# One core, a two-stage attention model: the once-a-sequence work on a new schedule, and the FFN's first layer in three passes of rounded parts

## The chip, the cores and the metric

One Trainium2 chip, one NeuronCore. The metric is the device time of one execution in microseconds (us). Engines are named as in the profile: PE is TensorE (PEld its weight loads), DVE is VectorE, ACT is ScalarE, POOL is GpSimd, SP is SyncE, which here only issues DMAs.

## The reference

The input x is 8 sequences of 512 tokens of 128 channels, fp32. A first attention with 16 heads of 8 channels runs over each whole sequence; the change does not touch it. Its result x1 goes through six layers, each of this form:

```python
def attn_layer(x, Wqkv, qs, ksc, Wo):      # 16 heads of 64, window of 32
    q, k, v = split(x @ Wqkv)              # 128 -> 3 * 1024
    q = l2norm(q) * qs;  k = l2norm(k) * ksc     # l2norm: t / max(norm(t), 1e-12)
    q = q * cos * scale + rotate_half(q) * sin * scale
    k = k * cos / scale + rotate_half(k) * sin / scale
    return local_attention(q, k, v) @ Wo   # softmax over 33 keys in reach

def ffn_layer(x, g, bln, W1, b1, W2, b2):
    xn = (x - mu) / sqrt(var + 1e-5) * g + bln
    a, gate = split(xn @ W1 + b1)          # 128 -> 2 * 341
    return a * gelu(gate) @ W2 + b2        # exact gelu

for i in range(6):
    x = attn_layer(shift_tokens(x), ...) + x
    x = ffn_layer(shift_tokens(x), ...) + x    # shift: half of the channels from the token before
```

## The kernel before

The program has two blocks of engine programs. The first does the 16-head attention over whole sequences. The second does the six layers, and only it is changed. It works through 48 iterations, six layers of eight sequences. An iteration is 16 **steps** (`k` from 0 to 15): four tiles of 128 tokens (`t`), and in each of them four groups of heads (`c`). In one step each engine does a part of a software pipeline:

- PE multiplies one unit of 512 q or k columns of a coming tile (`project`, three passes of rounded fp32r parts into the PSUM bank `Q0`), makes the scores of the current step (`scores`, into `SB`, a mask matmul first), transposes a rotated unit (`transpose_unit`, into `TB`), in even steps multiplies 512 v columns (`project_v`, into `Q1`), in every fourth step multiplies by Wo (`YB`), transposes the probabilities of the step before (`PB`) and multiplies the ones before that by v (`OB`).
- ACT copies the unit from `Q0` into `raw` (`raw_copy`), makes 1/norm of the unit before it (`rsqrt`: a logarithm and an exponential), does the four exponentials of the step out of `SB`, copies v (`value_copy`), squares `raw` (`square`), copies the transposed probabilities (`prT`).
- DVE sums the squares (`norms`: a reduce into `ss`, a maximum with 1e-24 into `ssc`), takes the negative maximum of the scores (`nm`) and multiplies it by 1/norm (`nms`, the bias of the exponentials), copies the transposed unit into `qT` or `kT`, multiplies `raw` by the two rotary tables (`rope`: `rot` and `t2`), takes the reciprocal of the sums, copies `OB` into `oTb`.
- POOL adds the two halves of the rotation, scales every second unit by 1/norm, and scales the probabilities.

The exponentials of step k are ended by their fourth accumulator read; the next step's mask matmul waits for that, since `SB` stands once. Each engine's queue is written out by hand in `body(it)` and runs in that order; semaphores alone hold the engines together. PE's iterations are unrolled; ACT, DVE and POOL run iterations 1 to 46 as a hardware loop.

Between these steps lies the work that comes once a sequence: the FFN of the sequence before, the shifted and transposed input of the next one, and an eighth of the next layer's weights, split into rounded parts. All of it shares the PSUM bank `YB`. The FFN stands thus: at k = 3 the shifted input and its statistics, at k = 4 the normalization (two POOL operations, L742 and L745), at k = 5 its transpose and the scale by the layer's gain (`xnT`), at k = 7, 8, 9 the three pieces of the gate (`hidden`, one fp32 matmul each, which the trace shows as two passes), each evicted by DVE with its bias (L1214), after the exponentials of k = 9 the GELU with a table load ahead of it and one behind it (L1061 to L1063), at k = 11, 12, 13 the three pieces of the other half, each multiplied into the gate by DVE (L1221), at k = 15 the second layer (L947) and the addition to X (L1227). In DVE's queue these stand at the end of a step, behind `oTb`.

## Time and profile before

| | |
|---|---|
| median of 3 runs | 5433.24 us (5429.5 to 5438.38) |
| the profiled execution | 5440.47 us, its span 5438.7 us |
| PE busy | 4945.7 us (91%), 45920 matmuls |
| DVE busy | 4847.6 us (89%), 10385 instructions |
| ACT busy | 3964.4 us (73%) |
| POOL busy | 2752.9 us (51%) |
| mean granted clock of TensorE | 0.955 |

The busy shares are means over the two blocks. The first block ends some 1.2 ms into the span; the rows that matter are those of the second. Matmuls are pipelined, so PE's busy time there is not its work: start-to-start distances of matmuls that follow each other without a wait are. The granted clock has two levels here: 1.00 is 2.4 GHz, 0.50 is 1.2 GHz.

### The profile page before, as it was taken

The numbers are of one execution on the slowest core, as the hardware profiler recorded it, in microseconds if no ns is written. First come the engines' busy times: TensorE is split into PE (matmuls) and PEld (weight loads), VectorE is DVE, ScalarE is ACT, GpSimd is POOL, SyncE is SP. The second block draws the span as 40 slices with busy tenths as digits, with TensorE's granted clock in tenths as the row PEclk, the third lists the DMA queues.
The fourth block names the chain that finished last, engine by engine and source line by source line (L and its number), as shares of the span: only waits on it lengthen the run. The fifth ranks groups of instructions, "written<-read, shape, count | busy, mean of one in ns | idle before, by whom it ended". The sixth has DMA issues, their size and how long they took to land. (4 is left out here: it accounts for less than half of the span.)

```text
span 5438.7 us, 139457 instructions
## 1 busy us (share of the span) xinstructions
PE 4945.7 (91%) x45920; PEld 3491.5 (64%) x45920; DVE 4847.6 (89%) x10385; ACT 3964.4 (73%) x12306; POOL 2752.9 (51%) x2605
## 2 busy tenths in 40 slices
PE   7999999978999999999999999999999999998997
PEld 5666666656666666666666666666666666666665
DVE  7888888879999999999999999999999999999997
ACT  3444444448888888888888888888788888888885
POOL 5555555545555555555555555555555555555553
PEclk9999999989999999999999999999999999999998
DMA  1000000001111111111111111111111111111111
GB/s 44 3 3 3 3 3 3 3 25 43 41 40 41 40 46 43 35 46 40 49 40 41 40 38 51 35 46 40 41 40 49 40 38 43 35 50 40 41 38 52
DMA packets 106119, 188.94 MB, mean 35 GB/s; under 512 B 20064, under 2 KB 26976, under 8 KB 105056
## 3 DMA queue, kind: packets, MB, share of 16 engines
q1 hardware_dynamic: 105440, 180.50, 12.2%
q8 instruction: 351, 5.75, 0.4%
q14 instruction: 328, 2.69, 0.2%
HBM read 25.23 MB, written 4.19 MB: 5 GB/s over the span
## 5 line engine op out<-in xcount | busy, mean ns | idle before, releaser
L734 POOL TENSOR_TENSOR pr<-pr,rs 128x384 f32<-128x384 f32 x768 | 634.8, 827 | 1511.0 <-DVE rs L1182 1511.0
L1026 ACT ACTIVATE pr<-SB,nms,inv 128x96 f32<-128x96 f32 x3072 | 1280.9, 427 | 141.6 <-DVE nms L1173 75.0
L718 POOL TENSOR_TENSOR rot<-rot,t 128x512 f32<-128x512 f32 x768 | 998.3, 1300 | 7.7 <-DVE t L1134 7.7
L1132 DVE TENSOR_TENSOR rot<-raw,tab 128x512 f32<-128x512 f32 x768 | 684.9, 892 | 118.4 <-ACT raw L990 118.4
L780 PE MATMUL Q<-whi,xs_hi 128*128 128x512 f32 x1152 | 632.1, 549 | 138.8 <-DVE kT L1153 71.5
L723 POOL TENSOR_TENSOR rot<-rot,inv 128x512 f32<-128x512 f32 x384 | 400.7, 1043 | 547.0 <-ACT inv L1002 547.0
L1026 ACT ACTIVATION_READ_ACCUMULATOR pr<-SB,nms,inv 128x1 f32 x3072 | 611.3, 199 | 0.0
L1134 DVE TENSOR_TENSOR t<-raw,tab 128x512 f32<-128x512 f32 x768 | 564.6, 735 | 0.0
L824 PE MATMUL OB<-prT,v 96*64 96x64 f32 x12288 | 546.1, 233 | 0.6 <-ACT prT L1042 0.6
L796 PE MATMUL TB<-ident,rot 128*128 128x128 f32 x3072 | 539.7, 302 | 3.3 <-POOL rot L723 3.3
L1140 DVE TENSOR_REDUCE ss<-sq 128x8 f32<-128x512 f32 x768 | 518.8, 675 | 22.4 <-ACT sq L1008 21.5
L1000 ACT ACTIVATE lg<-ssc 128x8 f32<-128x8 f32 x768 | 161.1, 210 | 516.0 <-DVE ssc L1143 511.2
L824 PEld LDWEIGHTS OB<-prT,v 96*64 96x64 f32 x12288 | 437.8, 142 | 151.0 <-issue 150.4
L346 PE MATMUL OB<-probsT,vg 128*128 128x512 f32 x1024 | 525.6, 596 | 0.0
L887 PE MATMUL PB<-ident,pr 128*96 128x128 f32 x3072 | 489.0, 284 | 26.6 <-ACT prT L1042 17.0
L990 ACT COPY raw<-Q 128x512 f32<-128x512 f32 x768 | 453.4, 590 | 74.1 <-PE Q L782 73.1
L1008 ACT ACTIVATE sq<-raw 128x512 f32<-128x512 f32 x768 | 493.1, 642 | 7.2 <-DVE ss L1140 7.2
L782 PE MATMUL Q<-wlo,xs_hi 128*128 128x512 f32 x1152 | 467.6, 406 | 0.0
L781 PE MATMUL Q<-whi,xs_lo 128*128 128x512 f32 x1152 | 467.4, 406 | 0.0
L802 PE MATMUL SB<-mask_b,ident_b 128*128 128x192 bf16 x1536 | 270.8, 260 | 206.5 <-ACT pr L1026 206.1
L810 PE MATMUL SB<-kT,qT 64*64 64x96 f32 x12288 | 452.3, 265 | 0.0
L1042 ACT COPY prT<-PB 96x512 f32<-96x512 f32 x768 | 443.5, 577 | 1.8 <-PE PB L887 1.6
(139 smaller groups left out, 11229.6 us busy)
## 6 DMA issues: line engine op xcount, KB each, us to landing
v<-vt SPq DMA_DIRECT2D x384, 192.0 KB, 2.5
v<-vt SPq DMA_DIRECT2D x384, 128.0 KB, 2.4
v<-vt SPq DMA_DIRECT2D x288, 64.0 KB, 1.9
stage<-in_next SPq DMA_DIRECT2D x47, 224.0 KB, 2.6
v<-vz SPq DMA_DIRECT2D x96, 64.0 KB, 1.9
fw<-in_fw SPq DMA_DIRECT2D x6, 537.0 KB, 3.6
wo<-in_wo SPq DMA_DIRECT2D x6, 512.0 KB, 4.4
x_scratch<-x1s SPq DMA_DIRECT2D x8, 256.0 KB, 2.0
```

What stands on the lines that cost most here:

```text
L346: pe.matmul(OB[:, :], vg[:, h % 2, j, :], probsT[:, h % 2, j, :], start=(h == 0 and j == 0), stop=(h == -1 and j == TILES - 1)).then_inc(s ...
L718: pool.tensor_tensor(rot[:, c, :], rot[:, c, :], t2[:, c % 2, :], ALU.add).then_inc(S["rot0"], 1)
L734: pool.tensor_tensor(pr[:, k % 2, :, :], pr[:, k % 2, :, :], rs[:, k % 2, :].unsqueeze(2).to_broadcast([P, 4, KEYS]), ALU.mult).then_inc(S ...
L780: pe.matmul(dst, hi, whi[:, cols], start=True, stop=False)
L796: last = pe.transpose(TB[:, j * P:(j + 1) * P], rot[:, c, j * P:(j + 1) * P], ident[:, :])
L824: last = pe.matmul(OB[rows, j * P + qb * QB:j * P + (qb + 1) * QB], v[:, t % 2, qb, lo:lo + HD], prT[:, ring, unit * P + 64 * qb:unit * P ...
L887: last_mm = pe.transpose(PB[0:KEYS, unit * P:(unit + 1) * P], pr[:, (k + 1) % 2, unit, :], ident[:, :])
L1008: nc.scalar.activation(sq[:, :], raw[:, c % 2, :], ACT.Square).then_inc(S["sq"], 1)
L1026: nc.scalar.activation(pr[:, k % 2, unit, :], SH[:, h, j * KEYS:(j + 1) * KEYS], ACT.Exp, bias=nms[:, k % 2, unit:unit + 1], scale=inv[:, ...
L1132: dve.tensor_tensor(rot[:, c, :].rearrange("p (h e) -> p h e", e=HD), heads, cos.to_broadcast([P, 8, HD]), ALU.mult)
L1134: dve.tensor_tensor(t2[:, c % 2, :].rearrange("p (h w e) -> p h w e", w=2, e=HD // 2), halves, sin.to_broadcast([P, 8, HD]).rearrange("p h ...
L1140: dve.tensor_reduce(ss[:, c, :], sq[:, :].rearrange("p (h e) -> p h e", e=HD), AX_X, ALU.add).then_inc(S["ss0"], 1)
```

## The change

All of it is in the second block.

1. `raw` is gone. `project` writes its units by turns into `Q0` and `Q1`; ACT squares them straight from PSUM, and `rope` reads them there. `project_v` still writes `Q1`, so the projection of an odd step waits until ACT has copied v (`vev`), and `project_v` waits for `rope`.
2. 1/norm is made for two units at a time, in even steps, by three ACT operations (a Relu with a bias takes the place of DVE's maximum, then logarithm and exponential), ahead of the exponentials. The negative maximum of the scores is written into two spare columns of `SB` instead of `nm`.
3. The once-a-sequence work is on other steps: transposes at k = 4, gate pieces at 5, 6, 7, the other half at 9, 10, 11, second layer at 12, addition at 13. DVE does its part of these, and the split of the coming weights (k = 2, 3, 5), in `between`, that is behind `norms` and ahead of the maximum. ACT loads the GELU table at the end of step 8, and the GELU stands ahead of the exponentials of step 9. The copies of the shifted input are on steps 13 and 14.
4. The normalization is four DVE operations (subtract and multiply in one) instead of two of POOL.
5. The FFN's first layer is three fp32r passes: ACT rounds `xnT` into `xn_hi`, DVE subtracts it into `xn_lo`, and POOL splits W1 once a layer into `w1_hi` and `w1_lo`.
6. ACT, DVE and POOL are unrolled like PE.

In the diff, `...` marks what is left out.

```diff
-                    exact_product(Q0[:, :], xsT, WINDOW + t * P, P, parity, lo).then_inc(S["qk"], 1)
+                    exact_product((Q0, Q1)[c % 2][:, :], xsT, WINDOW + t * P, P, parity, lo).then_inc(S["qk"], 1)
...
-                    pe.matmul(YB[0:m, :], fw[:, first_col + lo:first_col + lo + m], xnT[:, :], start=True,
+                    cols = slice(first_col + lo, first_col + lo + m)
+                    pe.matmul(YB[0:m, :], w1_p[0][:, cols], xn_p[0][:, :], start=True, stop=False)
+                    pe.matmul(YB[0:m, :], w1_p[0][:, cols], xn_p[1][:, :], start=False, stop=False)
+                    pe.matmul(YB[0:m, :], w1_p[1][:, cols], xn_p[0][:, :], start=False,
                               stop=True).then_inc(done, (4, 4, 8)[i])
...
-                            pe.wait_ge(S["raw"], n)
+                            at_least(pe, S["rope"], n - 1)
+                            if c % 2:
+                                pe.wait_ge(S["vev"], 8 * it + 3 + k // 2)
                             project(n, tt, c, parity, xsT)
...
                         if front and c % 2 == 0:
-                            pe.wait_ge(S["vev"], 8 * it + 2 + k // 2)
+                            pe.wait_ge(S["rope"], n)
                             project_v(tt, c // 2, parity, xsT)
...
-                        elif k == 5:
+                        elif k == 4:
                             pe.wait_ge(S["xn"], base)
...
-                        elif k in (7, 8, 9):
-                            i = k - 7
+                        elif k in (5, 6, 7):
+                            i = k - 5
+                            if i == 0:
+                                pe.wait_ge(S["w1l"], layer_of(it - 1) + 1)
+                                pe.wait_ge(S["xnl"], base)
...
+                        elif k in (9, 10, 11):
+                            i = k - 9
...
-                def rsqrt(n, t, c):
+                def rsqrt(n, t, half):
...
+                    u = slice(2 * half, 2 * half + 2)
                     act.wait_ge(S["ss"], n + 1)
+                    nc.scalar.activation(ssc[:, u, :], ss[:, u, :], ACT.Relu, bias=low[:, :],
+                                         scale=1.0).then_inc(S["over"], 2)
+                    act.wait_ge(S["over"], n + 1)
+                    nc.scalar.activation(lg[:, u, :], ssc[:, u, :], ACT.Ln, bias=low_scaled[:, :],
+                                         scale=NORM_SCALE).then_inc(S["lg"], 2)
...
+                        if k % 2 == 0 and not tail and not (last and k > 12):
+                            rsqrt(n - 1, (k + 3) // 4, (0 if k % 4 == 2 else 1))
...
+                        elif k == 9 and not first:
+                            m = HCH[2][1]
+                            act.wait_ge(S["ge"], base)
+                            nc.scalar.activation(gel[:, 0:2, :], gel[:, 0:2, :], ACT.Gelu).then_inc(S["act"], 8)
+                            nc.scalar.activation(gel[0:m, 2, :], gel[0:m, 2, :], ACT.Gelu).then_inc(S["act"], 8)
+                            nc.scalar.preload_act_table_set(EXP_LN)
...
+                        if k == 8 and not first:
+                            nc.scalar.preload_act_table_set(GELU)
...
+                def between(it, k, base, first, ends):
+                    if k == 2 and not ends:
+                        split_high(it)
+                    elif k == 3 and not ends:
+                        split_table(it)
+                    elif k == 5 and not ends:
+                        split_low(it)
...
                             norms(n - 1, (k + 3) % 4)
+                        between(it, k, base, first, tail or last)
...
+                        if k == 5 and not first:
+                            dve.wait_ge(S["xnh"], base)
+                            dve.tensor_tensor(xn_p[1][:, :], xnT[:, :], xn_p[0][:, :],
+                                              ALU.subtract).then_inc(S["xnl"], 16)
+                        elif k == 4 and not first:
+                            dve.wait_ge(ln_f[3], base)
+                            for j in range(TILES):
+                                dve.tensor_scalar(xs[:, j, :], xs[:, j, :], mv[:, j, 0:1], rstd[:, j:j + 1],
+                                                  ALU.subtract, ALU.mult).then_inc(S["xn"], 4)
```

Where instructions stand, at the places that the working below turns on. ACT around the GELU, before (`pr<-SB` are a step's exponentials, `prT` the copy of the transposed probabilities, `lg` and `inv` the two parts of 1/norm):

```order
L1026 ACTIVATE pr,sums_b<-SB,nms,inv 128x96 x4
L1008 ACTIVATE sq<-raw 128x512
L1042 COPY prT<-PB 96x512
L1061 ACT_TABLE_LOAD
L1061 ACTIVATE gel<-gel 128x1024
L1062 ACTIVATE gel<-gel 85x512
L1063 ACT_TABLE_LOAD
L988 REGISTER_ALU
L990 COPY raw<-Q 128x512
L1000 ACTIVATE lg<-ssc 128x8
L1002 ACTIVATE inv<-lg,log_scale 128x8
L1026 ACTIVATE pr,sums_b<-SB,nms,inv 128x96 x4
```

And now, with the even step behind it:

```order
L1054 ACTIVATE pr,sums_b<-SB,nms,inv 128x96 x4
L1000 COPY vt<-Q 128x512
L1069 COPY prT<-PB 96x512
L1073 ACT_TABLE_LOAD
L1018 ACTIVATE sq<-Q 128x512
L1043 ACTIVATE gel<-gel 128x1024
L1044 ACTIVATE gel<-gel 85x512
L1045 ACT_TABLE_LOAD
L1054 ACTIVATE pr,sums_b<-SB,nms,inv 128x96 x4
L1069 COPY prT<-PB 96x512
L1018 ACTIVATE sq<-Q 128x512
L1006 ACTIVATE ssc<-ss,low 128x16
```

The GELU stays between the exponentials of two steps, one step earlier; its table load has moved ahead of the square, the copies of `raw` are gone, and 1/norm comes in every second step with three operations.

DVE where it evicts the first gate piece, before (`ss` and `ssc` are `norms`, `nm` the maximum of the scores):

```order
L1182 RECIPROCAL rs<-sums_b 128x4
L1191 COPY oTb<-OB 128x256
L1213 REGISTER_ALU
L1214 TENSOR_SCALAR gel<-YB,fw 128x512
L1140 TENSOR_REDUCE ss<-sq 128x8
L1143 TENSOR_TENSOR ssc<-ss,least 128x8
L1166 TENSOR_REDUCE nm<-SB 128x4
L1173 TENSOR_TENSOR nms<-nm,inv 128x4
```

And now:

```order
L1144 TENSOR_TENSOR t<-Q,tab 128x512
L1221 TENSOR_TENSOR xn_lo<-xnT,xn_hi 128x512
L1230 RECIPROCAL rs<-sums_b 128x4
L1239 COPY oTb<-OB 128x256
L1150 TENSOR_REDUCE ss<-sq 128x8
L1177 TENSOR_SCALAR gel<-YB,fw 128x512
L1205 TENSOR_REDUCE SB<-SB 128x2x2
L1212 TENSOR_TENSOR nms<-SB,inv 128x4
```

The eviction has moved behind the reduce, `ssc` has left the engine, and the subtraction for `xn_lo` has come in ahead of the reciprocal.

PE at the end of the sixth step of an iteration (k = 6, where Wo is multiplied) and on to the next scores, before:

```order
L880 MATMUL YB<-wo,oTb 128x128 x8
L887 MATMUL PB<-ident,pr 96x128 x4
L824 MATMUL OB<-prT,v 64x64 x8
L780 MATMUL Q<-whi,xs_hi 128x512
L781 MATMUL Q<-whi,xs_lo 128x512
L782 MATMUL Q<-wlo,xs_hi 128x512
L802 MATMUL SB<-mask_b,ident_b 128x192 x2
```

And now:

```order
L895 MATMUL YB<-wo,oTb 128x128 x8
L902 MATMUL PB<-ident,pr 96x128 x4
L830 MATMUL OB<-prT,v 64x64 x8
L840 MATMUL YB<-xn_hi,w_hi 128x512
L841 MATMUL YB<-xn_lo,w_hi 128x512
L842 MATMUL YB<-xn_hi,w_lo 128x512
L786 MATMUL Q<-whi,xs_hi 128x512
L787 MATMUL Q<-whi,xs_lo 128x512
L788 MATMUL Q<-wlo,xs_hi 128x512
L808 MATMUL SB<-mask_b,ident_b 128x192 x2
```

A gate piece of three passes now stands between the longest step of PE and the next projection; before, the three pieces followed steps without Wo.

## Rows read from the trace of the kernel before

**Rows 1.** Stretches: us, busy us (count) of PE, PEld, DVE, ACT, POOL; PEclk, DMA.

```profile
3040.10:3127.39 87.29, 80.88 (x857) 58.95 (x856) 80.53 (x170) 71.48 (x229) 44.40 (x44) 0.92 0.15 40
3059.28:3061.24 1.96, 0.00 (x1) 0.00 (x1) 1.96 (x4) 1.83 (x10) 1.04 (x1) 0.89 0.00 0
3061.24:3067.66 6.42, 6.42 (x50) 4.70 (x50) 6.35 (x14) 5.57 (x19) 4.42 (x5) 0.50 0.24 61
```

**Rows 2.** Timeline of DVE: start us, us, engine, line, operation, shapes.

```profile
3077.24 0.18 DVE L1182 RECIPROCAL rs<-sums_b 128x4 f32<-128x4 f32 x1
3077.33 0.39 DVE L1191 COPY oTb<-OB 128x256 f32<-128x256 f32 x1
3077.64 0.74 DVE L1214 TENSOR_SCALAR gel<-YB,fw 128x512 f32<-128x512 f32 x1
3078.30 0.67 DVE L1140 TENSOR_REDUCE ss<-sq 128x8 f32<-128x512 f32 x1
3079.01 0.58 DVE L1143 TENSOR_TENSOR ssc<-ss,least 128x8 f32<-128x8 f32 x1
3079.52 0.54 DVE L1166 TENSOR_REDUCE nm<-SB 128x4 f32<-128x384 f32 x1
3080.10 0.16 DVE L1173 TENSOR_TENSOR nms<-nm,inv 128x4 f32<-128x4 f32 x1
...
3080.78 1.11 DVE L1132 TENSOR_TENSOR rot<-raw,tab 128x512 f32<-128x512 f32 x1
...
3085.92 0.68 DVE L1132 TENSOR_TENSOR rot<-raw,tab 128x512 f32<-128x512 f32 x1
```

**Rows 3.** Timeline of POOL, beside rows 2.

```profile
3078.28 1.29 POOL L718 TENSOR_TENSOR rot<-rot,t 128x512 f32<-128x512 f32 x1
3080.30 1.04 POOL L723 TENSOR_TENSOR rot<-rot,inv 128x512 f32<-128x512 f32 x1 [0.73 <-ACT inv L1002]
```

**Rows 4.** Timeline of ACT: steps' last accumulator reads, a first exponential, a value copy.

```profile
3077.00 0.21 ACT L1026 ACTIVATION_READ_ACCUMULATOR pr<-SB,nms,inv 128x1 f32 x1
...
3080.30 0.43 ACT L1026 ACTIVATE pr<-SB,nms,inv 128x96 f32<-128x96 f32 x1
...
3081.85 0.21 ACT L1026 ACTIVATION_READ_ACCUMULATOR pr<-SB,nms,inv 128x1 f32 x1
3081.94 0.59 ACT L995 COPY vt<-Q 128x512 f32<-128x512 f32 x1
```

**Rows 5.** Timeline of PE, one step with Wo, to the next step's mask.

```profile
3067.66 0.34 PE L802 MATMUL SB<-mask_b,ident_b 128*128 128x192 bf16 x2
3067.93 0.56 PE L810 MATMUL SB<-kT,qT 64*64 64x96 f32 x16
...
3069.61 1.95 PE L880 MATMUL YB<-wo,oTb 128*128 128x128 f32 x16
3071.39 0.60 PE L887 MATMUL PB<-ident,pr 128*96 128x128 f32 x4
...
3072.53 0.50 PE L780 MATMUL Q<-whi,xs_hi 128*128 128x512 f32 x1
...
3073.35 0.34 PE L802 MATMUL SB<-mask_b,ident_b 128*128 128x192 bf16 x2
```

**Rows 6.** Groups by line, whole span: count, busy us, mean ns, idle before, releasers.

```profile
L1143 DVE TENSOR_TENSOR ssc<-ss,least 128x8 f32<-128x8 f32 x768 | 419.7, 546 | 26.5
L1097 DVE TENSOR_TENSOR xs_lo<-YB,xs_hi 64x512 fp32r<-64x512 f32 x48 | 32.8, 683 | 1.5
L1002 ACT ACTIVATE inv<-lg,log_scale 128x8 f32<-128x8 f32 x768 | 231.1, 301 | 25.1
L1061 ACT ACT_TABLE_LOAD x48 | 61.6, 1283 | 14.6 <-DVE gel L1214 14.6
L1061 ACT ACTIVATE gel<-gel 128x1024 f32<-128x1024 f32 x48 | 50.8, 1059 | 0.5
L947 PE MATMUL YB<-fw,gel 128*128 128x128 f32 (+1 forms) x1152 | 143.3, 281 | 0.9 <-DVE gel L1221 0.9
```

More of the change, by code:

```diff
@@ L52 @@
 EXP_LN = "natural_log_exp_and_others"
+GELU = "gelu_and_others"
 NORM_SCALE = 2.0 ** 16
+NORM_FLOOR = 1.0e-24
 def at_least(eng, sem, value):
@@ L576, in build @@
             "xin fx fxa xlo xs1 "
-            "qk raw sq ss0 ss lg rsq nms "
+            "qk sq ss over lg rsq nms "
             "rope rot0 rot tr tev "
@@ L760, in _ @@
                 body(0, first=True)
-                with pool.Fori(1, ITERS - 1) as it:
+                for it in range(1, ITERS - 1):
                     body(it)
@@ L983, in copy_xs @@
                     at_least(act, S["vm"], base // 2 + 8)
-                    for part in range(2):
+                    for part in parts:
                         nc.scalar.copy(xs1[part][:, :], xs0[part][:, :]).then_inc(S["xs1"], 8)
-                def raw_copy(n, c):
-                    act.wait_ge(S["qk"], n + 1)
-                    at_least(act, S["rope"], n - 1)
-                    nc.scalar.copy(raw[:, c % 2, :], Q0[:, :]).then_inc(S["raw"], 1)
                 def value_copy(it, t, half):
@@ L1016, in body @@
                         if front:
-                            raw_copy(n, c)
-                        if not tail and not (last and k > 12):
-                            rsqrt(n - 1, (k + 3) // 4, (k + 3) % 4)
+                            square(n, c)
+                        if k % 2 == 0 and not tail and not (last and k > 12):
+                            rsqrt(n - 1, (k + 3) // 4, (0 if k % 4 == 2 else 1))
+                        if k == 4 and not first:
+                            layernorm_rstd(nc, mv, eps, log_var, rstd, ln_f[1], ln_f[2], ln_f[3], base - 16, 16)
+                        elif k == 5 and not first:
+                            act.wait_ge(S["xnt"], base)
+                            act.wait_ge(S["fw"], 16 * (layer_of(it - 1) + 1))
+                            nc.scalar.activation(xnT[:, :], YB[:, :], ACT.Identity, bias=fw[:, FW_G + 1:FW_G + 2],
+                                                 scale=fw[:, FW_G:FW_G + 1]).then_inc(S["xnT"], 16)
+                            act.wait_ge(S["xnT"], base)
+                            nc.scalar.copy(xn_p[0][:, :], xnT[:, :]).then_inc(S["xnh"], 16)
+                        elif k == 9 and not first:
[4 more added lines that the diff above has]
+                            nc.scalar.preload_act_table_set(EXP_LN)
+                        elif k in (13, 14) and not tail and not last:
+                            copy_xs(base, (k - 13,))
                         if not tail:
@@ L1031, in body @@
                                                      ).then_inc(S["exp"], 1)
-                        if k == 4 and not first:
-                            layernorm_rstd(nc, mv, eps, log_var, rstd, ln_f[1], ln_f[2], ln_f[3], base - 16, 16)
-                        if front:
-                            if c % 2 == 0:
-                                value_copy(it, t + 1, c // 2)
-                            square(n, c)
+                        if k == 3 and not first:
+                            act.wait_ge(S["xr"], base)
+                            xa = X[:, bass.ds(TILES * ((it - 1) % BATCH), TILES), :]
+                            nc.scalar.copy(xs[:, :, 0:DIM // 2], xa[:, :, 0:DIM // 2]).then_inc(S["xf"], 16)
+                        if front and c % 2 == 0:
+                            value_copy(it, t + 1, c // 2)
                         if not (first and k == 0) and not (tail and k > 0):
@@ L1194, in body @@
                             shifted_low(base)
[L1195 to L1203 removed]
+                        if k == 3 and not first:
                             dve.wait_ge(S["sh"], base)
@@ L1263, in _ @@
                 body(0, first=True)
-                with dve.Fori(1, ITERS - 1) as it:
+                for it in range(1, ITERS - 1):
                     body(it)
```

203 lines of the change are left out of this document (87 added, 116 removed).

## The prediction

> **What bounds the kernel now.** I read the stretches first: one iteration, from the mask of its first step to the next iteration's, takes 87.29 us, and DVE is busy for 80.53 of them, ACT for 71.48, POOL for 44.40 [rows 1]. PE's 80.88 there is pipelined; its own work I count from starts. A step with Wo holds 4.87 us of it, from the mask at 3067.66 to the next projection at 3072.53, of which Wo itself, to the transposes at 3071.39, is 1.78; a projection is 0.82 [rows 5]. The same step without Wo is 4.87 - 1.78 = 3.09, and an odd step, which has no v projection (0.78, nearly the same three passes), 2.3. With the FFN that makes some 74 us per iteration. So DVE bounds most steps, and the reader is to see why in its timeline: the maximum with 1e-24 (`ssc`, 8 columns) takes 0.58 and in the mean 546 ns, 768 times, while `nms` with 4 columns takes 0.16 [rows 2, 6]. In that step POOL works from 3078.28 to 3079.57, and `ssc` ends at 3079.59 [rows 2, 3]; `rot` takes 1.11 where POOL's second operation is beside it and 0.68 where not [rows 2, 3]. DVE thus loses time to POOL on top of its own work. Two more things cost: PE stands still for 1.96 us ahead of the mask at 3061.24, and the next 6.42 us have a granted clock of 0.50, the lower level of 1.2 GHz [rows 1]. The iteration's mean of 0.92 makes it 0.08 x 87.29 / 0.5 = 14 us in all at that level.
>
> **The change part by part.** I work out each step as the time from the end E of one step's exponentials to that of the next, by what comes after what in the new queues. From the rows: E is the end of the last accumulator read, 3077.21, and the next 3082.06, so that step took 4.85; the reciprocal starts 0.03 after E; 0.09 later `oTb`, 0.31 later the next operation; a reduce has a pitch of 0.6 to 0.67; an eviction 0.66; maximum to `nms` 0.58; `nms` to the first exponential 0.20; the four exponentials to E 1.76 [rows 2, 4]. I let the mask come 0.05 after E when PE is free (an estimate, as for the reciprocal); the scores end 0.83 after the mask's start [rows 5], and I let the maximum start at 0.90.
>
> *Off DVE.* 16 `ssc` at 0.546 are 8.7 us; eight `rot` that read PSUM instead of `raw`, at 0.68 instead of 1.11, would be 3.4, if the wait for POOL goes with the operand; four normalizations of 128 columns add at most 4 x 0.39 (that is `oTb`, twice as wide), `xn_lo` 0.68 as L1097 [rows 2, 6]. DVE comes to about 80.5 - 11 = 69.5 and is the bound no longer. The sixteen copies of `raw` leave ACT too. What is late next is the ring of one step, through PE, DVE and ACT.
>
> *Odd steps.* The projection now writes `Q1`, and waits until v has been copied out of it in the step before. That copy stands behind the exponentials: it starts 0.11 before E and takes 0.59 [rows 4], so with 0.15 for the handing over (an estimate) PE projects from E + 0.63, and behind it in PE's queue stand the mask and the scores, for which everyone waits. Mask at 0.63 + 0.82 = 1.45, maximum 2.35, `nms` 2.93, exponentials 3.13, E again at 4.9. That is k = 1 and 15; k = 3 gets 5.0, since Wo ahead of it delays PE a little.
>
> *Even steps.* No projection waits there, but 1/norm does: `ss` from 0.43 to 1.10, then three ACT operations that depend on each other, at 0.30 each by L1002 [rows 6] (bounds: 0.2, as `nms` on DVE, to 0.4, for another queue turn), `nms` at about 2.1, exponentials 2.33, E at 4.1: k = 0. With a gate eviction or product between `ss` and the maximum: 0.43 + 0.60 + 0.66 + 0.58 + 0.20 + 1.75 = 4.2 for k = 8, 10, 12. An odd and an even step make 9.0, eight pairs 72, where the bound before was sixteen steps of 4.85 or more, 77.6. So 5.4 us per iteration come free; the FFN's new places take them back:
>
> - k = 2: the two `xlo` subtractions (0.68 each) at the end of k = 1 push `ss`, and the weight split stands ahead of the maximum: 5.3.
> - k = 4: statistics at the end of k = 3, the variance's logarithm and exponential in ACT ahead of the step's exponentials: 6.4.
> - k = 5: DVE normalizes behind `rope` of k = 4, so that the four operations end about 1.1 after E. The transposes, `xnT` and `xn_hi` (0.6 each) follow, all ahead of the exponentials in ACT's queue, and the next projection stands behind the transposes in PE's. PE has nothing to do for some 2.8 us. 5.3 at full clock; I take the pause as the one of 1.96 us [rows 1], after which the clock was 0.50, and so 6.2.
> - k = 6: `xn_lo` comes behind `rope` again, the gate piece waits for it, and project and mask wait behind the piece: 5.8, 0.4 of it clock.
> - k = 7: the step with Wo (4.87), a gate piece, and the projection (0.82 each, three passes as in a projection; the two fp32 passes that they replace took about as much) bring the mask to 6.5 after the one before it, and E with it: 6.5.
> - k = 9: ACT alone: v copy and `prT` 0.59 and 0.58, table 1.28, square 0.5, GELU 1.06 and about 0.6 for its short part, table 1.28, exponentials 1.75 [rows 4, 6], less what runs into each other: 7.4. It was one step later before and 8.1 long; the table load that moved ahead of the square gains little, since everything stands in the same queue.
> - k = 11: Wo, another piece and the projection give 5.7; after PE's wait of k = 9 I add 1.5 for the clock: 7.2.
> - k = 13: the second layer, 143.3 / 48 = 3.0 us of records per iteration [rows 6], about 2.7 by starts, stands behind 3.09 us of k = 12: 6.4.
> - k = 14: a copy of the shifted input ahead of the exponentials: 4.7.
>
> By fours: 4.1 + 4.9 + 5.3 + 5.0 = 19.3; 6.4 + 6.2 + 5.8 + 6.5 = 24.9; 4.2 + 7.4 + 4.2 + 7.2 = 23.0; 4.2 + 6.4 + 4.7 + 4.9 = 20.2. Together 87.4, against 87.29.
>
> *The rest at nothing.* POOL splits W1 six times in all and loses the two normalizations; it is idle for half of an iteration [rows 1], and the split would cost its own 2 us a time, 12 in all, if it were not. Three engines become straight code; more instructions are fetched, which nothing here prices: between 0 and, if every iteration paid one step's slack of 0.5 us, +24. SP's waits (the chunk, the coming weights behind the second layer) come earlier or stay within the sequence, and nothing but its own transfers queues behind them.
>
> *A rule against the change.* In rows 6, L1097 reads PSUM and SBUF, 512 columns, in 683 ns; `rot` of before, from SBUF alone, takes 0.68 [rows 2]: no price for PSUM at this size. The Trainium skill (VectorE: DVE Perf Modes, "The TRN2 errata") states 120 fixed cycles for a PSUM source against 58 for SBUF. By that, an estimate from the page, `nms`, which now reads PSUM, would take 65 ns more, in a place where every step waits, some +49 us; by the row, nothing. I go by the row.
>
> **The sum.** 47 iterations x 0.1 = +5. The first has no FFN: 72 and some 2 for the weights against 77.6, -3. 5440.5 + 5 - 3 = 5442, and less 7.2 for what the profiled execution is above the median, 5435.
>
> **The rivals.**
>
> R1, PE keeps its clock. For it: PE's pause at k = 5 is cut up by the transposes, and at k = 9 it has the first other piece to do. Against it: 1.96 us were enough before [rows 1]. Then 0.9 (k = 5), 0.4 (k = 6) and 1.5 (k = 11) are not paid: 48 x -2.8 = -134, 5300.
>
> R2, slower: the half clock outlasts the step. The place is the two steps with Wo that follow the pauses, k = 6 and 10. They hold 4.87 us of PE work and PE bounds what follows; from the point where the lower clock reaches into Wo, each us of it costs half a us that nothing covers. The row has 6.42 us for one stretch [rows 1], 3.2 lost, 6.4 for two, of which about 1.5 lies in slack ahead of E: 4.9 instead of my 2.8. 48 x 2.1 = +100, 5535. For it: 14 us per iteration were low before. Against it: no wait of the new order is longer than before at k = 10.
>
> R3, the change does not do what it says: DVE waits for POOL with a PSUM operand as it did without. `rot` then stays at 1.11, DVE at 73 us, still under the ring, except in the steps where `xn` and `xn_lo` stand behind `rope`: 2 x 0.43 x 48 = +41, 5476. The same chance stands for a PSUM operand that makes `nms` itself longer. By the Trainium skill's page above, with its 65 ns, that would be 5484.
>
> **How the numbers follow.** Forecast 0.50, R1 0.25, R2 0.20, R3 0.05. The forecast's own errors are those of 16 hand-made steps: 0.1 us in each ring is 1.6 us per iteration, so +-65: 5370 to 5500. About 0.2%, 11 us, is what a measurement of this kernel can tell from no change; of the forecast's 0.50 that leaves 0.13 within it, 0.17 under it, 0.20 over it. Faster 0.17 + 0.25 = 0.42, same 0.13, slower 0.20 + 0.20 + 0.05 = 0.45. The range goes from R1 to R2, 5295 to 5540, and leaves out about 0.1 at each end.
>
> **What the profile of the changed kernel would show.** DVE under 72 us per iteration, `nms` at 0.16 to 0.2, and most of PE's idle time ahead of the projection and the mask. Odd steps: the mask 1.45 after E, released by `vt`. Even steps: `nms` released by `inv`. The long steps are k = 9, 11, 7, 13, 4, 5; PEclk is 0.50 behind k = 5 and k = 9. Wrong would be: a ring well off 4.1 and 4.9, by an operation with PSUM operands that is not as long as the rows say; DVE still busy for 80 us; transposes of k = 4 that start before E; or a clock of 1.00 throughout.

## The result and the profile after

| | before | after |
|---|---|---|
| median, us | 5435.81 (4 runs, 5429.5 to 5438.64) | 5350.55 (4 runs, 5348.98 to 5354.64) |
| ratio to before | | 0.9846 (95%: 0.9829 to 0.9863) |
| profiled span, us | 5438.7 | 5347.0 |
| mean iteration, us | 87.22 | 85.28 |
| granted clock | 0.955 | 0.969 |

The changed kernel is 1.5% faster. The forecast was no change; the time lies in the range, but the direction was missed. From the ends of the exponentials the 91.7 us between the two spans split into 1.1 up to the first of them, 6.9 in the rest of the first iteration, 47 x 1.94 = 91.4 in the others, and 7.6 lost again in the tail (57.98 instead of 50.34 after the last exponentials).

A stand is a time in which PE has nothing to run; a low stretch is one at a granted clock of 0.50. Stretches of the kernel after; the columns are those of [rows 1]. First a whole iteration, then PE's stand ahead of the transposes (that of k = 5) and the low stretch of that iteration, then its stand ahead of the mask of k = 10 and what follows.

```profile
2988.80:3074.32 85.52, 75.12 (x862) 57.89 (x863) 69.23 (x159) 63.46 (x206) 42.28 (x41) 0.98 0.16 41
3097.01:3099.85 2.84, 0.00 (x1) 0.00 (x0) 2.84 (x9) 2.66 (x13) 1.04 (x1) 1.00 0.01 3
3105.22:3108.63 3.41, 3.38 (x12) 2.20 (x16) 1.63 (x3) 0.57 (x2) 2.06 (x2) 0.50 0.00 0
3127.77:3129.75 1.98, 0.00 (x0) 0.00 (x1) 0.02 (x1) 1.97 (x10) 0.00 (x0) 1.00 0.00 0
3129.75:3137.00 7.25, 7.25 (x86) 5.85 (x87) 6.21 (x14) 5.12 (x16) 5.19 (x5) 1.00 0.13 29
```

DVE is busy for 69.23 us instead of 80.53 [rows 1], as forecast (69.5), and no longer the bound. The low stretch starts 5.4 us behind the stand of 2.84, where a second stand, of 1.73 ahead of the gate piece, ends. The reader is to see the last line: behind a stand of 1.98 us, as long as the one in [rows 1], PE goes on at 1.00.

Timeline of DVE after, an even step with a gate eviction, the counterpart of [rows 2]:

```profile
3118.11 0.18 DVE L1230 RECIPROCAL rs<-sums_b 128x4 f32<-128x4 f32 x1
3118.20 0.39 DVE L1239 COPY oTb<-OB 128x256 f32<-128x256 f32 x1
3118.51 0.67 DVE L1150 TENSOR_REDUCE ss<-sq 128x8 f32<-128x512 f32 x1
3119.11 0.74 DVE L1177 TENSOR_SCALAR gel<-YB,fw 85x512 f32<-85x512 f32 x1
3119.76 0.55 DVE L1205 TENSOR_REDUCE SB<-SB 128x4 f32<-128x384 f32 x1
3120.35 0.16 DVE L1212 TENSOR_TENSOR nms<-SB,inv 128x4 f32<-128x4 f32 x1
```

`ssc` is gone, the eviction stands in its place, and `nms`, now with an operand in PSUM, still takes 0.16. The group by line (the columns are those of [rows 6]) shows `rot` at its unblocked length in the mean of 768 steps; the longest takes 692 ns, and 335 of them start while POOL is in an operation:

```profile
L1142 DVE TENSOR_TENSOR rot<-Q,tab 128x512 f32<-128x512 f32 x768 | 522.4, 680 | 6.5 <-ACT sq L1018 6.5
```

Timeline of ACT after, 1/norm in a step k = 0, and the matching `nms` of DVE (E of the step before is 3074.26):

```profile
3075.47 0.31 ACT L1006 ACTIVATE ssc<-ss,low 128x16 f32<-128x16 f32 x1 [0.25 <-DVE ss L1150]
3075.87 0.31 ACT L1009 ACTIVATE lg<-ssc,low_scaled 128x16 f32<-128x16 f32 x1
3076.27 0.31 ACT L1012 ACTIVATE inv<-lg,log_scale 128x16 f32<-128x16 f32 x1
3076.49 0.41 ACT L1054 ACTIVATE pr<-SB,nms,inv 128x96 f32<-128x96 f32 x1
```

```profile
3075.89 0.16 DVE L1212 TENSOR_TENSOR nms<-SB,inv 128x4 f32<-128x4 f32 x1
```

`nms` is over 0.44 before the first exponential. The even step is held by ACT's own queue, since the three operations stand ahead of the exponentials; `nms` does not wait for them, though the prediction had it so.

Timeline of ACT after, from the v copy of k = 8 to the exponentials of k = 9:

```profile
3122.19 0.59 ACT L1000 COPY vt<-Q 128x512 f32<-128x512 f32 x1
3122.66 0.59 ACT L1069 COPY prT<-PB 96x512 f32<-96x512 f32 x1
3123.27 1.28 ACT L1073 ACT_TABLE_LOAD   x1
3124.56 0.60 ACT L1018 ACTIVATE sq<-Q 128x512 f32<-128x512 f32 x1
3125.05 1.05 ACT L1043 ACTIVATE gel<-gel 128x1024 f32<-128x1024 f32 x1
3126.00 0.62 ACT L1044 ACTIVATE gel<-gel 85x512 f32<-85x512 f32 x1
3126.64 1.28 ACT L1045 ACT_TABLE_LOAD   x1
3127.94 0.43 ACT L1054 ACTIVATE pr<-SB,nms,inv 128x96 f32<-128x96 f32 x1
```

Timeline of PE after: its waits of k = 5, 6, 9 and 10, from two iterations, with what ended them in brackets:

```profile
3014.69 0.66 PE L931 MATMUL YB<-ident,xs 128*128 128x128 f32 x4 [3.18 <-DVE xs L1226]
...
3020.08 0.47 PE L840 MATMUL YB<-xn_hi,w_hi 128*128 128x512 f32 x1 [1.73 <-DVE xn_lo L1221]
...
3122.93 0.47 PE L786 MATMUL Q<-whi,xs_hi 128*128 128x512 f32 x1 [1.28 <-ACT vt L1000]
...
3129.75 0.34 PE L808 MATMUL SB<-mask_b,ident_b 128*128 128x192 bf16 x2 [1.98 <-ACT pr L1054]
```

These are the four waits that the prediction named. Step by step, from E to E in us, means over 47 iterations (k = 5 and 6 trade places, so their sum counts); the last two columns are experiments below:

| k | before | forecast | after | e_fill2 | g_best |
|---|---|---|---|---|---|
| 0 | 5.40 | 4.1 | 3.98 | 3.98 | 4.46 |
| 1 | 5.24 | 4.9 | 4.85 | 4.85 | 3.81 |
| 2 | 5.21 | 5.3 | 5.41 | 5.41 | 5.25 |
| 3 | 5.33 | 5.0 | 5.02 | 5.02 | 4.98 |
| 4 | 6.01 | 6.4 | 6.22 | 6.22 | 5.82 |
| 5 + 6 | 10.86 | 12.0 | 12.14 | 10.47 | 9.49 |
| 7 | 5.20 | 6.5 | 6.38 | 6.38 | 5.52 |
| 8 | 4.84 | 4.2 | 4.24 | 4.24 | 4.24 |
| 9 | 5.14 | 7.4 | 7.38 | 7.39 | 7.40 |
| 10 | 8.11 | 4.2 | 4.23 | 4.24 | 4.24 |
| 11 | 5.14 | 7.2 | 5.69 | 5.65 | 5.83 |
| 12 | 5.15 | 4.2 | 4.23 | 4.23 | 4.23 |
| 13 | 5.62 | 6.4 | 6.17 | 6.17 | 6.32 |
| 14 | 4.82 | 4.7 | 4.49 | 4.49 | 4.11 |
| 15 | 5.12 | 4.9 | 4.83 | 4.83 | 5.05 |
| sum | 87.22 | 87.4 | 85.28 | 83.58 | 80.75 |

One step is off by 1.5 us, k = 11; the others by up to 0.23.

### The profile page after: what moved, and what is told of

Read it like the earlier page. It is cut to its first block and busy times, and to the rows that moved or that the text cites. A ratio compares the mean times of both kernels' runs of the same rounds, so it can differ in the third digit from the quotient of the medians.

```text
span 5347.0 us, 133134 instructions
## 1 busy us (share of the span) xinstructions
PE 4750.4 (89%) x46208; PEld 3503.1 (66%) x46208; DVE 4303.7 (80%) x9857; ACT 3594.2 (67%) x11205; POOL 2666.1 (50%) x2522
## 3 DMA queue, kind: packets, MB, share of 16 engines
HBM read 25.23 MB, written 4.19 MB: 6 GB/s over the span
## 5 line engine op out<-in xcount | busy, mean ns | idle before, releaser
L1018 ACT ACTIVATE sq<-Q 128x512 f32<-128x512 f32 x768 | 459.6, 598 | 493.9 <-PE Q L788 478.1
L1205 DVE TENSOR_REDUCE SB<-SB 128x4 f32<-128x384 f32 x768 | 429.8, 560 | 356.2 <-PE SB L816 356.2
L786 PE MATMUL Q<-whi,xs_hi 128*128 128x512 f32 x1152 | 545.4, 473 | 159.7 <-ACT vt L1000 148.5
L830 PE MATMUL OB<-prT,v 96*64 96x64 f32 x12288 | 532.7, 230 | 0.6 <-issue 0.6
L1142 DVE TENSOR_TENSOR rot<-Q,tab 128x512 f32<-128x512 f32 x768 | 522.4, 680 | 6.5 <-ACT sq L1018 6.5
L1144 DVE TENSOR_TENSOR t<-Q,tab 128x512 f32<-128x512 f32 x768 | 521.7, 679 | 0.0
L802 PE MATMUL TB<-ident,rot 128*128 128x128 f32 x3072 | 517.5, 292 | 1.6 <-POOL rot L726 1.6
L902 PE MATMUL PB<-ident,pr 128*96 128x128 f32 x3072 | 473.6, 278 | 2.5 <-POOL pr L737 2.5
L405 ACT ACTIVATE probsA<-SB,nmx 128x512 f32<-128x512 f32 x256 | 176.2, 688 | 345.6 <-DVE nmx L529 321.4
L802 PEld LDWEIGHTS TB<-ident,rot 128*128 128x128 f32 x3072 | 331.0, 144 | 96.9 <-issue 10.4
```

The costliest lines, as they stand in the source:

```text
L786: pe.matmul(dst, hi, whi[:, cols], start=True, stop=False)
L802: last = pe.transpose(TB[:, j * P:(j + 1) * P], rot[:, c, j * P:(j + 1) * P], ident[:, :])
L830: last = pe.matmul(OB[rows, j * P + qb * QB:j * P + (qb + 1) * QB], v[:, t % 2, qb, lo:lo + HD], prT[:, ring, unit * P + 64 * qb:unit * P ...
L902: last_mm = pe.transpose(PB[0:KEYS, unit * P:(unit + 1) * P], pr[:, (k + 1) % 2, unit, :], ident[:, :])
L1142: dve.tensor_tensor(rot[:, c, :].rearrange("p (h e) -> p h e", e=HD), heads, cos.to_broadcast([P, 8, HD]), ALU.mult)
L1144: dve.tensor_tensor(t2[:, c % 2, :].rearrange("p (h w e) -> p h w e", w=2, e=HD // 2), halves, sin.to_broadcast([P, 8, HD]).rearrange("p h ...
```

## The experiments

All ratios are to the kernel before, measured on the same chip as the experiment; the changed kernel stands at 0.9846. Steps and low stretches are read from the profiled execution of each, over the 47 iterations behind the first.

**The clock, with PE's stands of k = 5 and 6 filled.** Theory: the half clock comes of PE's stands, and costs where PE is on the path. Rival: it costs nothing.

```diff
-                            pe.wait_ge(S["xn"], base)
                             pe.wait_ge(S["xsd"], base)
+                            for j in range(16):
+                                pe.transpose(YB[:, (j % 4) * P:(j % 4 + 1) * P], ident[:, :], ident[:, :])
+                            pe.wait_ge(S["xn"], base)
...
+                                pe.wait_ge(S["xnT"], base)
+                                for j in range(8):
+                                    pe.transpose(YB[:, (j % 4) * P:(j % 4 + 1) * P], ident[:, :], ident[:, :])
                                 pe.wait_ge(S["xnl"], base)
```

> Edit: PE fills its two waits around the normalization with idle transposes of the identity into YB (16 ahead of the wait for xn at k = 4, 8 ahead of the wait for xn_lo at k = 5); nothing else. Theory 1 (the clock falls because PE stands still there, 2.83 and 1.07 to 1.73 us in the trace of after, and the half clock lies on PE's path in k = 5 and 6): granted clock 1.00 in nearly all iterations, k = 5 and 6 together 11.3 instead of 12.14 us, 47 x -0.85 = -40, 5310 us. Rival (the clock there costs nothing, since the wait for xn and xn_lo sets the steps): 5350, same within 10.

Measured: 5346.55 us, ratio 0.9827 (0.9811 to 0.9844), which cannot be told from the changed kernel. Yet k = 5 and 6 fell from 12.14 to 10.46, more than expected, and k = 11 rose from 5.69 to 7.01. The windows of e_fill behind the stand of k = 10, which is as long as in the changed kernel, 1.98 us, show why:

```profile
3130.90:3132.45 1.55, 1.53 (x24) 1.21 (x25) 1.55 (x4) 1.23 (x3) 1.30 (x2) 1.00 0.00 0
3132.45:3135.86 3.41, 3.41 (x16) 3.21 (x15) 2.79 (x7) 2.85 (x11) 2.27 (x3) 0.50 0.00 0
```

In the changed kernel 47 low stretches start in k = 4 to 6, in 46 of the 47 iterations, and one in k = 10, in the one iteration that is left; in e_fill none in k = 4 to 6 and 40 in k = 10. The low clock went from one stand to the other and took the gain back.

**All stands filled.** The edit adds to e_fill, ahead of the mask of k = 10:

```diff
+                        if k == 10 and not tail and not first:
+                            pe.wait_ge(S["tev"], n - 2)
+                            for j in range(14):
+                                pe.transpose(TB[:, (j % 4) * P:(j % 4 + 1) * P], ident[:, :], ident[:, :])
                         if not tail:
                             at_least(pe, S["exp"], 4 * (base + k))
```

> Edit: the idle transposes of e_fill, and 14 more into TB between the projection and the mask of k = 10, where PE stands 1.98 us while ACT does the GELU. In e_fill the half clock left k = 5 and 6 (5.82 to 5.25 and 6.32 to 5.22) but came behind k = 10 in 40 of 47 iterations (k = 11 from 5.69 to 7.01). Theory (one of the two stands is always followed by the half clock, whichever is not filled; with both filled none is): k = 11 back at 5.66, 47 x -1.35 = -63 against e_fill, ratio to before 0.971, about 5280 us. Rival (what decides lies elsewhere; the low stretch moves on to the stands of k = 1, 3 or 9, 0.8 to 1.3 us, or stays): same as e_fill, 0.982.

Measured: 5270.74 us, ratio 0.9693 (0.9677 to 0.9709); k = 11 is 5.65. An iteration of e_fill2, in the columns of [rows 1]:

```profile
2955.40:3039.31 83.91, 78.02 (x900) 60.66 (x900) 69.16 (x159) 63.36 (x206) 42.32 (x41) 1.00 0.16 42
```

The clock stays at 1.00, at the price of some 38 idle transposes. The theory holds; the low clock still cost the changed kernel 1.7 us an iteration, all of it in k = 5 and 6.

**Only the stand of k = 10 filled** (the edit above alone).

> The changed kernel with the fill at k = 10 only. If the clock falls behind one of the two stands whichever is left: nothing changes, the half clock stays behind k = 5, ratio 0.985 as without the fill. If a stand of k = 10 held the clock of k = 5 down or up: k = 5 and 6 move by more than 0.3.

Measured: 5348.8 us, ratio 0.9831 (0.9815 to 0.9847), the same as without. 48 low stretches stay in k = 4 to 6, which take 12.12 us. So the clock of k = 5 and 6 does not depend on the stand of k = 10, while that of k = 10 fell in 40 iterations instead of one once the stands of k = 5 and 6 were filled.

**A longer stand at k = 10**, by one more GELU on ACT, whose result is not used.

```diff
+                            nc.scalar.activation(scr[:, :], fw[:, 0:2 * HID], ACT.Gelu)
                             nc.scalar.activation(gel[:, 0:2, :], gel[:, 0:2, :], ACT.Gelu).then_inc(S["act"], 8)
```

> Edit: one more GELU of 682 columns ahead of the real one at k = 9, into a scratch tensor; its result is not used. It lengthens ACT's chain and PE's stand ahead of the mask of k = 10 from 1.98 to about 2.75 us. Theory 1a (k = 11 kept its full clock only because PE's stand was short enough; at the length of the one at k = 5 the clock falls after it): k = 9 +0.75, k = 11 from 5.7 to 7.2, 47 x 2.25 = +106, 5456 us. Rival 1b (what PE did before the stand decides, not its length): k = 9 +0.75 alone, +35, 5386 us.

Measured: 5374.5 us, ratio 0.9872 (0.9853 to 0.9892). k = 9 takes 8.05 (+0.67); 11 low stretches start in k = 9 and 10, and k = 11 is 6.04 in the mean; k = 5 and 6 fell by 0.63 at the same time, with low stretches there in 41 iterations instead of 46. That is nearer to 1b: with 0.7 us more, the stand still mostly goes without a fall. Length alone does not decide.

**The same stands filled in the kernel before.** Did the change gain by the clock? The edit puts the same idle transposes into TB ahead of the mask of k = 5 (14), and of the projection and the mask of k = 11 (7 each).

> The kernel before with idle transposes into TB where PE stands: 14 ahead of the mask of k = 5 (1.96 us), 7 each ahead of the projection and the mask of k = 11 (1.16 and 1.07). Theory (DVE bounds the steps of before, so its low clock cost little: the means of k = 3, 5, 12, 13 over their shortest times, 0.2 + 0.1 + 0.3 + 0.2): clock near 1.00, at most -0.8 an iteration, ratio 0.993 to 1.000. Rival (the clock is what the change gained): ratio near 0.985.

Measured: 5426.65 us, ratio 0.9977 (0.9966 to 0.9988), clock 0.989 instead of 0.955. At these places the low clock cost the kernel before 0.3 us an iteration, nearly all of it in k = 12; that it cost so little fits DVE as the bound. The change's gain is not the clock's; under the new schedule the low clock costs more, 1.7.

**The GELU back behind the exponentials of k = 9.**

> Edit: the GELU and its two table loads back behind the exponentials and prT of k = 9, as before; all else new. Ring theory: k = 9 falls from 7.38 to 4.85; k = 10 has prT 0.58, table 1.28, GELU 1.67, table 1.28, square 0.5, 1/norm 0.9, nms and exponentials 2.0 in one chain, 8.2 instead of 4.23; together +1.4, 47 x 1.4 = +68, 5418 us; with a half clock after PE's longer stand up to 5490. Rival (the same ACT work at another place of the same queue, no difference): 5350.

The edit moves the block of the GELU below `prT` of k = 9, with the GELU table's load ahead of it. Measured: 5386.87 us, ratio 0.9904 (0.9887 to 0.992). k = 9 is 4.86 and k = 10 7.92: together 12.78 against 11.62, +1.16 where +1.4 was expected. The chain is the one foreseen, and a half clock came behind it in only 4 iterations. The whole iteration got longer by 0.76 alone, since k = 5 and 6 (-0.26) and k = 11 (-0.22) had less of the low clock.

**The normalization back on POOL.** The edit puts the two POOL operations of the kernel before back, and takes DVE's four away.

> Edit: the normalization back on POOL, two operations of 1.15 and 1.04 behind the scaling of the probabilities of k = 4; all else new. Ring theory: xn then comes 3.2 us after E instead of about 0.1, the transposes, xnT, xn_hi and the exponentials of k = 5 wait for it: k = 5 from 5.8 to about 8.6 and a longer stand of PE, 47 x +2.9 = +136, ratio 1.010, slower than before. Rival (POOL's two operations are hidden as they were before, and the step stays DVE's): 0.985.

Measured: 5574.81 us, ratio 1.0257 (1.0239 to 1.0274), slower than before. k = 5 takes 9.93 instead of 5.82. POOL and PE of e_pooln in that step:

```profile
3109.26 1.41 POOL L744 TENSOR_TENSOR xs<-xs,mv 128x512 f32<-128x512 f32 x1
3110.81 1.04 POOL L747 TENSOR_TENSOR xs<-xs,rstd 128x512 f32<-128x512 f32 x1
```

```profile
3111.90 1.11 PE L939 MATMUL YB<-ident,xs 128*128 128x128 f32 x4 [6.36 <-POOL xs L747]
```

PE stands for 6.36 us, and its four transposes then take 1.11, where those of the changed kernel's rows above take 0.66; over the 6.80 us from there the mean granted clock is 0.55. The step got longer by 4.1 and not 2.9: `xn` comes 3.65 after E in the mean and not 3.2 (POOL's first operation takes 1.39 in the mean where 1.15 was taken), and the half clock behind the stand was not in the sum. The transposes at k = 4 need the normalization on DVE.

**The maximum with 1e-24 back on DVE.**

```diff
-                    act.wait_ge(S["ss"], n + 1)
-                    nc.scalar.activation(ssc[:, u, :], ss[:, u, :], ACT.Relu, bias=low[:, :],
-                                         scale=1.0).then_inc(S["over"], 2)
...
+                    if c % 2:
+                        dve.wait_ge(S["ss"], n + 1)
+                        dve.tensor_tensor(ssc[:, c - 1:c + 1, :], ss[:, c - 1:c + 1, :], least[:, :, :],
+                                          ALU.max).then_inc(S["over"], 2)
```

> Edit: the maximum with 1e-24 back on DVE, for two units at a time in even steps (128 x 16), in place of ACT's Relu. If DVE still waits for POOL there as it did before (0.55 of 0.17): even steps k = 0, 4, 14 +0.25, and k = 2, 6, 8, 10, 12, where the FFN's operation stands behind it on DVE, +0.5: +2.5 to 3, ratio 1.009. If it does not (0.17): between -0.1 and +0.2 in each even step, ratio 0.984 to 0.988.

Measured: 5581.93 us, ratio 1.0263 (1.0246 to 1.028), slower than before: 90.05 us an iteration, k = 8, 10 and 12 at 5.51 instead of 4.23. The iteration got longer by 4.8 where 2.5 to 3 was expected; these three steps alone by 1.27 each and not 0.5. The group by line, and the operation beside POOL's, in e_dvemax:

```profile
L1152 DVE TENSOR_TENSOR ssc<-ss,least 128x16 f32<-128x16 f32 x384 | 353.0, 919 | 40.8 <-DVE ss L1148 0.9
```

```profile
3051.76 1.17 DVE L1152 TENSOR_TENSOR ssc<-ss,least 128x16 f32<-128x16 f32 x1
```

```profile
3051.62 1.28 POOL L722 TENSOR_TENSOR rot<-rot,t 128x512 f32<-128x512 f32 x1
```

16 columns take 0.92 us in the mean; this one ends at 3052.93, when POOL's does (3052.90). So it goes throughout: 295 of the 384 meet a POOL operation and take 1.14 in the mean, nearly all ending 30 to 34 ns behind it, and the other 89 take 0.18. In the kernel before 616 of 768 `ssc` end 22 to 27 ns behind a POOL operation, and the other 152 take 0.17. This wait, not the instruction, is what left DVE with the change. The Trainium skill (GPSIMD Engine Reference, "Specifications") names contention with DVE instructions that have two SBUF inputs; by that rule, the trace agrees: `ssc` has two, `rot` of [rows 2] had two and took 1.11, and `rot` after has one in PSUM and takes 0.68 in every step.

**ACT and DVE as hardware loops again.**

> Edit: ACT and DVE run iterations 1 to 46 as a hardware loop again (POOL stays unrolled). My working put straight code at 0 to +24 us for fetching. Theory (fetching is hidden, and the loop costs register operations that are hidden as well): 0.985, within 0.002. Rival (the straight code is part of the gain, since waits against registers and the branch stand in the rings): slower by 0.5 us or more an iteration, 0.989 or above.

Measured: 5379.89 us, ratio 0.9892 (0.9876 to 0.9909): the rival. k = 0 takes 4.63 instead of 3.98 and k = 1 5.06 instead of 4.85; k = 11 has 0.36 more, with 12 low stretches in k = 10. The group of the squares in e_fori has a wait on issue that the changed kernel has not:

```profile
L1018 ACT ACTIVATE sq<-Q 128x512 f32<-128x512 f32 x768 | 459.4, 598 | 516.8 <-PE Q L788 457.7 <-issue 26.3 <-DVE ss L1150 18.6
```

These 26.3 us all lie at k = 0, the loop's turn, but on 25 turns. Seen from E, the square of k = 0 starts 1.41 us behind it in the mean of 45 turns, 0.35 in the changed kernel: 40 of the turns have 1.04 to 1.47, and every eighth, at iterations 9, 17, 25, 33 and 41, has 2.21 to 3.55. The Trainium skill (Runtime: NRT & Kernel Launch, "Instruction fetch mechanics") says that a taken branch whose target is not among the loaded pages makes the engine wait until that page is fetched; the stall at k = 0 alone fits that. Why every eighth is longer is not shown. k = 5 and 6 fell by 0.63 with fewer low stretches, so the iteration as a whole got longer by 0.6.

**The FFN's first layer back to one fp32 matmul a piece**, with xn_hi, xn_lo and the split of W1 gone.

> Edit: the FFN's first layer back to one fp32 matmul a piece from xnT and fw; xn_hi, xn_lo and the split of W1 are gone; the rest of the new schedule stays. Ring theory: the first gate piece no longer waits for rope and xn_lo of k = 5, so the mask of k = 6 comes 0.2 (full clock) to 2 us (half clock) after E instead of 2.9 on average; 47 x -0.9 to -2.6, about -60, 5290 us (5230 to 5310). Rival (three passes are what saves PE time, 0.80 against 0.83 a piece and more at half clock; the wait is hidden): 5350 to 5360.

Measured: 5337.62 us, ratio 0.9805 (0.9789 to 0.9821), a third of what was expected. k = 5 and 6 fell to 11.06, but 10 low stretches came up in k = 10, in iterations that also have one in k = 4 to 6, and k = 11 rose to 6.16. With the stands filled it can be read clean:

> On e_fill2. Edit: the FFN's first layer back to one fp32 matmul a piece; xn_hi, xn_lo and the W1 split are gone, and with them the fill ahead of xn_lo. Ring theory (with a full clock): the mask of k = 6 comes 0.2 after E instead of 1.76, k = 6 is 4.3 to 4.5 and k = 7 6.4: about -1.0 to -1.5, ratio 0.953 to 0.958. Rival (three passes are shorter on PE and pay for the wait): 0.969 or above.

Measured: 5221.35 us, ratio 0.9605 (0.9589 to 0.9621), 82.45 us: k = 5 is 4.85 and k = 6 4.24, against 10.47 for both; k = 11 and 13 have 0.15 to 0.17 more, since an fp32 piece is longer on PE: from its start to the second pass of the projection behind it 1.19 us, and 1.03 with three passes. So the three passes cost this schedule 1.1 us an iteration: what they save on PE is less than the wait for `xn_lo` behind `rope`.

**Two operations for 1/norm** (the Relu left out, its floor kept in the logarithm's bias), on e_fill2.

> On e_fill2 (all three stands of PE filled; ratio 0.969, 83.58 us an iteration). Edit: 1/norm by two ACT operations instead of three; the Relu is left out, and its floor stays in the logarithm's bias. Ring theory: the even steps in which 1/norm is late (k = 0, 4, 14) lose 0.33 each, those with an FFN operation of DVE (k = 8, 10, 12) and the odd ones nothing: -1.0, ratio 0.960. Rival (the maximum and nms set the even steps, as nms starts 1.62 after E): nothing, 0.969.

Measured: 5238.94 us, ratio 0.9632 (0.9616 to 0.9648). k = 0, 4 and 14 got shorter by 0.40 each and k = 2 by 0.10; k = 5 gave 0.40 of k = 4 back (5.64), and k = 15 0.23. The iteration got shorter by 0.64 and not 1.0. So 1/norm does hold those even steps, 0.4 per operation, which is the pitch in ACT's rows above.

**v copied ahead of the exponentials in k = 0, 2, 8, 14**, on e_fill2.

> On e_fill2. Edit: ACT copies v ahead of the exponentials in k = 0, 2, 8, 14 instead of behind them. Ring theory of odd steps (projection waits for the v copy, mask 1.40 after E): in k = 1, 3, 15 the mask comes 0.05 after E and the steps fall from 4.85 to about 3.65; k = 9 loses 0.5 of ACT's chain; k = 0 gains 0.45, k = 8 0.2, k = 2 and 14 under 0.1. Together -3.3, ratio 0.940. Rival (DVE, busy 69 us, bounds two steps together at 8.6): only -0.2 to -0.5 a pair, ratio 0.960 to 0.966.

Measured: 5262.98 us, ratio 0.9674 (0.9658 to 0.969): a gain of 0.16 us an iteration, less than even the rival had. The mask of k = 1, 3 and 9 comes 0.05 to 0.08 after E, as expected, and k = 1 (3.81), 15 (4.19) and 9 (6.91) get shorter, but k = 3 stays at 5.00, and the four even steps pay 0.45 to 0.57, about the copy's length, which now stands in ACT's queue ahead of their exponentials. The ring of odd steps is the one described; when it is shortened, another bound lies close behind it. In k = 3 that is again DVE's wait for POOL, in an operation with both inputs in SBUF that the change put ahead of the maximum:

```profile
3055.37 1.27 POOL L721 TENSOR_TENSOR rot<-rot,t 128x512 f32<-128x512 f32 x1
3055.54 1.24 DVE L1129 TENSOR_TENSOR tab<-ctab,stage 128x128 f32<-128x128 f32 x1
```

This table product ends 0.14 behind POOL's operation. It takes 1.24 or more in 46 of its 47 executions, and 0.28 in the other.

**All together**, with the second and third gate piece at k = 7 and 8, where none follows Wo; then with v copied early in k = 0 alone.

> All together: the fills at k = 4 and 10, the fp32 first layer, v copied early in four steps, 1/norm in two operations, and the second and third gate piece moved from k = 6, 7 to k = 7, 8, so that none follows Wo (k = 7 loses 0.8). If the parts add: 83.58 - 1.2 - 0.8 - 3.3 - 0.3 = 78.0 us, 48 x -5.6 = -268 against e_fill2, ratio 0.920. If PE or DVE becomes the bound: 80 to 81, ratio 0.94 to 0.945; if the low clock comes back, up to 1.5 us an iteration more.

> f_all, but v is copied early only in k = 0: in f_vsel k = 0 and 1 together went from 8.83 to 8.29, while k = 2 and 3 went from 10.43 to 10.86 and k = 8 and 9 from 11.63 to 11.72. Expected: k = 2 and 3 back to 10.34, k = 8 and 9 to 11.63, k = 14 and 15 the same: 81.21 - 0.4 = 80.8, ratio 0.945. Rival (the early copies freed ACT for something later): 0.949 or above.

Measured: f_all 5158.74 us, ratio 0.9485 (0.9469 to 0.9501), 81.21 us an iteration instead of 78.0, since the early copies gave little; g_best 5132.78 us, ratio 0.9436 (0.942 to 0.9452), 80.75. k = 7 fell to 5.52 in both, 0.86 where 0.8 was expected. g_best beats both kernels, by 5.6% and 4.2%.

## Why the prediction missed

- **What bounded the kernel before: right.** DVE did, through its waits for POOL. b_fill shows that the clock was not it, and e_dvemax that one small operation put back on DVE undoes the change. What the missing `raw` copies and 1/norm for two units gave by themselves was not measured.
- **Off DVE: right in the reason, and in the size by luck,** 69.23 against 69.5 us. The terms named (8.7 and 3.4 less 1.6 and 0.7) add up to 9.8 and not to 11, so to 70.7. The rest came from two operations that were not counted, `t` and `nms`, before and after, which lost their waits too, 16 x (0.056 + 0.040) = 1.5:

```profile
L1134 DVE TENSOR_TENSOR t<-raw,tab 128x512 f32<-128x512 f32 x768 | 564.6, 735 | 0.0
L1144 DVE TENSOR_TENSOR t<-Q,tab 128x512 f32<-128x512 f32 x768 | 521.7, 679 | 0.0
L1173 DVE TENSOR_TENSOR nms<-nm,inv 128x4 f32<-128x4 f32 x768 | 154.5, 201 | 26.3
L1212 DVE TENSOR_TENSOR nms<-SB,inv 128x4 f32<-128x4 f32 x768 | 123.9, 161 | 26.3
```

- **R3** fell: `rot` is at most 692 ns in all 768 steps. The 65 ns that the Trainium skill (VectorE: DVE Perf Modes, "The TRN2 errata") led to for a PSUM source on `nms` did not appear: 0.16 in [rows 2] and 0.16 after; the row was the right guide.
- **Odd steps: right,** 4.85 and the mask at 1.40. **Even steps: right in size,** 3.98 and 4.23 for 4.1 and 4.2. For k = 0 that is in part luck: wrong was who waits, ACT's queue and not `nms`, and the three operations have a pitch of 0.40, where 0.30 was taken.
- **The step that failed: "after PE's wait of k = 9 I add 1.5 for the clock: 7.2"** at k = 11. It is 5.69. The price was right: in the one iteration in which the low clock came there k = 11 took 7.21, and in e_fill, where it came in 40 of 47, 7.01 in the mean of all. The condition failed: a stand of 1.98 us, the length of [rows 1], is followed by 1.00 in 46 of 47 iterations. In the kernel before that length was a fair guide: the stand of k = 5 goes with a low stretch that starts in k = 4 or 5 in 24 of the 26 iterations in which it is 1.94 to 1.96 us, and in 8 of the 21 in which it is 1.47 to 1.50. It did not carry over to another place of another schedule. This step makes 1.5 of the 2.1 us by which the iteration was misjudged, 71 of 100 us. The other 0.6 are mainly small terms of k = 4, 13, 14, 0 and 7, each 0.1 to 0.2 too long. The time is off by 85 us and not by 100, since the tail and the 7.2 us taken off for the profiled execution went the other way.
- **k = 5 and 6: right together,** 12.14 for 12.0, with 1.7 of it clock (e_fill2) where 1.3 was priced.
- **The first iteration** got shorter by 6.9 where 3 was worked out. **The tail,** +7.6, was put at nothing. 4.4 of it are loads of ACT's tables: the GELU starts 5.8 us behind the last gate eviction instead of 1.4, as the logarithm and the exponential of the final normalization now stand between its table load and itself, and two of the five loads behind the last exponentials are theirs and one brings the GELU's table back; before there were two in all. Wo takes 3.79 there instead of 2.05; the rest is not accounted for.

```profile
5318.17 1.28 ACT L1073 ACT_TABLE_LOAD   x1
5321.11 1.28 ACT L77 ACT_TABLE_LOAD   x1 [1.66 <-DVE mv_o L71]
5322.78 1.28 ACT L79 ACT_TABLE_LOAD   x1
5324.30 1.28 ACT L1043 ACT_TABLE_LOAD   x1
5327.19 1.28 ACT L1045 ACT_TABLE_LOAD   x1
```

- **Straight code** was given a bound that reached only to a loss. Undone, in ACT and DVE, it costs 0.6 us an iteration: a gain of the change that the prediction did not count.
- **R1** was half true: the clock held at k = 10, not at k = 5. **R2** did not come. Its 14 us of low clock are those of one iteration; the mean over 47 is 8.8 in the kernel before and 5.1 after.
- **The range:** 0.1 us in each of 16 steps makes 75 us over 47 iterations, not 65.

What stays open is what decides whether a stand is followed by the lower clock. The same 1.98 us at k = 10 are followed by it in 1 of 47 iterations and, with an edit five steps earlier, in 40 of 47. That the stands trade in the changed kernel is shown: no iteration has a low stretch at both places, and none has it at neither. It is no rule, as in e_dvemax 37 iterations have one at both. Why is not shown.

## What to carry to other kernels

When one engine is relieved, work out the ring of waits that is next, step by step from rows: here all steps but one came out within 0.25 us (k = 5 and 6 taken together), while a lump for the clock decided the sign. A price for the half clock needs its condition as well as its size: give it as a case with a chance, or fill the stands with idle matmuls, all of them at once, since filling those of one place moved the loss or left it where it was. And a small operation with both inputs in SBUF on DVE is priced by what POOL runs beside it, not by its columns.
